# Weighing the values in quarters, with the norm and the cross query moved

## The chip, the cores and the metric

The kernel runs on the 8 cores of one Trainium2 chip, four on each of two dies. Each core computes 4 of the 32 batch entries on its own; nothing is exchanged. A core has TensorE (PE: matmuls; weight loads are a queue of their own, PEld), VectorE (DVE), ScalarE (ACT), GpSimd (POOL) and SyncE (SP, which here only issues DMAs). They run side by side and wait for one another on semaphores. The metric is the time of one launch on the device, in microseconds, of the slowest core.

## What is computed

A transformer block on 32 sequences of 128 tokens with 128 features: self-attention with 16 heads of 8 features, cross-attention to a side input, a gate, and a gated feed-forward layer. Cut to what matters here:

```python
x = rmsnorm(tokens) * (1 + 0.1 * tanh(scale)) + shift
q, k, v = split(x @ qkv_w.T + qkv_b); q, k = rope(q), rope(k)
tokens = tokens + softmax(mask(q @ k.T / sqrt(8))) @ v @ out_w.T + out_b      # self
query = rmsnorm(tokens)
cq, ck, cv = query @ wq.T, rmsnorm(side) @ wk.T, rmsnorm(side) @ wv.T         # + biases
update = softmax(mask(cq @ ck.T / sqrt(8))) @ cv @ mha_out_w.T + mha_out_b    # cross
tokens = tokens + sigmoid([tokens, update] @ gate_w + gate_b) * update
g, val = split(rmsnorm(tokens) @ gu_w.T + gu_b)
out = tokens + silu(g) * val @ down_w.T + down_b
```

## The kernel before

**Units and bursts.** The work of attention is cut into 8 units: units 0 to 3 are the self-attention of batches 0 to 3, units 4 to 7 their cross-attention. A unit has four steps of four heads. For each step TensorE makes two score products: *a*, queries by keys, of which VectorE takes the row maxima (`maxima`), and later *b*, keys by queries with the maximum already taken off, of which ScalarE takes the exponentials (`exps`) into `probs`. A *burst* does two *a* steps of a unit and two *b* steps of a unit further back together, since each uses only 32 of the 128 rows of the array: first one matmul each that writes mask or maximum into the bank (lines 301 and 311, the "mask rows"), then four heads' products (lines 319 and 325). There are 17 bursts; the loop over `k` runs the first 12, the last 5 are written out. In the middle of an odd burst stands the mean square of the tokens (`mean_square`, line 370).

**The gaps between bursts.** What else TensorE has to do stands between bursts, in the order of the code. TensorE takes its instructions strictly in that order, and so do the other engines.

Behind an even burst `k` (from 4 on, `n = (k - 4) // 2`) stands the *short gap*: the out product of batch `n` (`out_product`, line 361), and a side product: the cross keys behind burst 4, the cross values behind burst 6 (line 262), one bias column behind burst 8 (line 366), nothing behind burst 10.

Behind an odd burst stands the *long gap*: `turn_tops` transposes the maxima of a unit (ScalarE copies them to `top_t`, line 703, and the next burst needs that); then `weigh(n + 1, 0)` and `weigh(n + 1, 1)`, the product of `probs` with the values (line 349), in two halves of eight heads. Between the halves `turn_root` (line 376) transposes the reciprocal root of the tokens' mean square, made by GpSimd (line 541), into a bank of PSUM. VectorE multiplies the tokens by it (`keep_norm2`, line 892) and TensorE makes the cross query from the result (`dense`, line 267).

**Weighing.** `weigh(n, r)` waits until the exponentials of both steps of its half are there (`exp_done`), and does two sets `j` of four matmuls; the four of a set lie in four groups of 32 columns of the array and in 32 partitions each of the bank `ps_o`. The heads of a set are every second one of the half. Behind the second half VectorE divides (`divide`: transpose line 870, reciprocal, product, transpose into `att` line 880), and `att` is what the out product or, from unit 4 on, the cross attention's `out_mo` reads.

**Banks.** `take` gives a product one of the two general banks G0 and G1, the one used longer ago, or the bank named by `at`. It lets TensorE wait until the last reader of that bank is done.

**What sets the order.** VectorE's loop does for odd `k`: two maxima, then `keep_norm2`; for even `k`: the division, two maxima, `keep_t1`. ScalarE's loop does two exponentials per burst, and `keep_top` behind those of an odd burst. An even burst needs the second maximum of the odd burst before it (`max_done`), since that bank is written again.

Of the kernel before, what the change touches and what calls it, by code (L numbers as in the profile page):

```python
# [16 lines left out]
B, S, D = 32, 128, 128  # L17
# [45 lines left out]
def wait(eng, sem, value):  # L63
    if value > 0:
        eng.wait_ge(sem, value)


def build(nc, x_tok, x_feat, side_tok, mask, tables, cols, w_early, w_mid, w_late, gu_rows, out):
    with ExitStack() as ctx:
# [99 lines left out]
        def taken(eng, key, first=None):  # L169

            k, _, before, readers = held_at[key]
            eng.wait_ge(emptied[k], before + (first or readers))
# [4 lines left out]
        def of(b, n=1):  # L177
            return slice(b * S, (b + n) * S)
# [33 lines left out]
        def _(pe):  # L212
# [123 lines left out]

            def weigh(n, r):

                ph, b = divmod(n, NB)
                u = n % 2  # L340
                if r == 0:
                    taken(pe, "v" if ph == SELF else "cv")
                    wait(pe, o_taken, n)
                pe.wait_ge(exp_done, NQ * n + 2 * (r + 1))
                for j in range(2):
                    for c in range(4):
                        h = 8 * r + 2 * c + j
                        at = 26 * h - 8 * j
                        mm = pe.matmul(  # L349
                            ps_o[32 * c:32 * c + 32, u * 256:(u + 1) * 256].rearrange(  # L350
                                "p (b r q) -> p r b q", r=2, q=32)[:, r],
                            v_pad[ph][:, b, at:at + 32],
                            probs[:, u, of(h)].rearrange("k (b q) -> k b q", q=32),
                            start=(j == 0), stop=(j == 1))
                if r == 1:
                    mm.then_inc(pv_done, 1)

# [68 lines left out]
            for k in range(BURSTS - 5):  # L426
# [3 lines left out]
                if not even:  # L430
# [5 lines left out]
                    if n >= -1:  # L436
                        weigh(n + 1, 0)
                    if 0 <= n < NB:
                        turn_root(("r2", n), 2, n)
                    if n >= -1:  # L440
                        weigh(n + 1, 1)
                    if 0 <= n < NB:
                        taken(pe, ("r2", n))
                        dense(("cq", n), wm[:, W_CQ, :], norm2[:, of(n)])
                    if k == 3:
# [20 lines left out]
                if k == 8:  # L466
                    pe.wait_ge(wl_s, 16)
                    bias_product("mob", wl[:, W_MO, :], C_CVB)
            burst(12)
            out_mo(0, G0)  # L470
            gate_product(0, G1)
            burst(13)
            turn_tops(6, G0)
            weigh(5, 0)
            squares_3(0, G1)
            weigh(5, 1)
            burst(14)
# [6 lines left out]
            turn_tops(7, G0)  # L484
            weigh(6, 0)
            squares_3(1, G2)
            burst(16)
            weigh(6, 1)
            hidden_units(0, 1, G0)
            root_3(1, G2)  # L490
            weigh(7, 0)
            out_mo(2, B0)
            weigh(7, 1)
            gate_product(2, B1)
# [43 lines left out]
        def _(pool):  # L538
# [85 lines left out]
            for ph in range(2):  # L624
                heads = v_pad[ph][:, :, :].rearrange("t b (n c) -> t (b n) c", c=52)
                pool.memset(heads[:, :, 16:17], 1.0).then_inc(pads_set, 1)
                pool.memset(heads[:, :, 35:36], 1.0).then_inc(pads_set, 1)
            pool.wait_ge(pads_set, 5)
# [209 lines left out]
        def _(dve):  # L838
# [119 lines left out]
            for k in range(BURSTS - 5):  # L958
# [4 lines left out]
                if k == 2:  # L963
                    rope(3)
                for step in a_steps(k):
                    maxima(*step)
                if even and 0 <= n < NB:
                    keep_t1(n)
                if not even and 0 <= n < NB:
                    keep_norm2(n)  # L970
                if k == 0:
# [124 lines left out]
```

## Time and profile before

| | |
|---|---|
| time, median of 3 runs | 87.98 us (87.94 to 88.53) |
| the profiled execution's own time | 88.94 us |
| span of its slowest core, first to last instruction | 87.1 us |
| spans of the 8 cores | 84.8 to 87.1 us |
| busy share of the span: PE, PEld, DVE, ACT, POOL | 88%, 68%, 60%, 52%, 33% |

The times of the profile are counted from the first instruction of the slowest core. A busy share is a mean over stages with different limits, and a matmul's row lasts longer than the step to the next one, since matmuls are pipelined; what an instruction waited for stands in brackets at the end of its row.

### The profile page before, as it was taken

The numbers are of one execution on the slowest core, as the hardware profiler recorded it, in microseconds if no ns is written. First come the engines' busy times: TensorE is split into PE (matmuls) and PEld (weight loads), VectorE is DVE, ScalarE is ACT, GpSimd is POOL, SyncE is SP. The second block draws the span as 40 slices with busy tenths as digits, with TensorE's granted clock in tenths as the row PEclk, the third lists the DMA queues.
The fourth block names the chain that finished last, engine by engine and source line by source line (L and its number), as shares of the span: only waits on it lengthen the run. The fifth ranks groups of instructions, "written<-read, shape, count | busy, mean of one in ns | idle before, by whom it ended". The sixth has DMA issues, their size and how long they took to land.

```text
span 87.1 us, 2711 instructions; the slowest of 8 cores (84.8 to 87.1 us)
## 1 busy us (share of the span) xinstructions
PE 76.9 (88%) x1111; PEld 59.3 (68%) x1111; DVE 52.5 (60%) x132; ACT 45.4 (52%) x116; POOL 28.7 (33%) x63
## 2 busy tenths in 40 slices
PE   3924998799989999999999999798899999999970
PEld 1304595589967567867667567666786869889960
DVE  4510629899756666666857757686711667648340
ACT  2800565668778872773663663863719735521200
POOL 7940032845910223723723722704200300350000
PEclk9999999999999999999999999999999999999999
DMA  1582699700000000000000000000000000100111
GB/s 42 120 101 105 118 289 224 258 32 8 4 8 0 4 8 0 0 8 0 0 0 8 0 4 8 0 0 8 0 0 0 8 0 0 30 0 8 30 30 30
DMA packets 2484, 3.24 MB, mean 37 GB/s; under 512 B 412, under 2 KB 1820, under 8 KB 2472
## 3 DMA queue, kind: packets, MB, share of 16 engines
q1 hardware_dynamic: 2184, 2.99, 12.7%
q10 hardware_dynamic: 288, 0.08, 1.3%
q8 instruction: 9, 0.15, 0.8%
q14 instruction: 3, 0.02, 0.1%
HBM read 2.80 MB, written 0.26 MB: 35 GB/s over the span
## 4 chain that ended last, share of the span: by engine, by line
PE 66%; ACT 12%; DMA 8%; issue 5%; DVE 5%; SPq 0%; DVEq 0%
PE ps_a L319 9%; ACT probs L697 8%; DMA we<-w_early 8%; PE ps_o L349 6%; PE ps_b L325 5%; PE ps_g L256 5%; PE ps_g L399 4%; PE ps_g L319 4%; PE ps_g L267 3%; PE ps_a L301 3%; PE ps_g L413 3%; PE ps_b L399 2%; PE ps_g L262 2%; PE ps_b L311 2%; PE ps_g L247 2%
## 5 line engine op out<-in xcount | busy, mean ns | idle before, releaser
L697 ACT ACTIVATE probs<-ps_b 128x512 f32<-128x512 f32 x30 | 16.7, 596 | 12.2 <-PE ps_b L325 12.2
L325 PE MATMUL ps_b<-by_head,keys 32*128 32x128 f32 x240 | 17.7, 274 | 0.0
L862 DVE TENSOR_REDUCE top<-ps_a 128x4 f32<-128x512 f32 x21 | 13.9, 684 | 5.8 <-PE ps_a L319 3.2
L319 PE MATMUL ps_a<-keys,by_head 32*128 32x128 f32 x168 | 17.0, 275 | 0.0
L325 PEld LDWEIGHTS ps_b<-by_head,keys 32*128 32x128 f32 x240 | 16.2, 186 | 0.0
L319 PEld LDWEIGHTS ps_a<-keys,by_head 32*128 32x128 f32 x168 | 15.7, 186 | 0.2
L349 PE MATMUL ps_o<-probs,v_pad 128*32 128x128 f32 x256 | 10.3, 279 | 0.7 <-ACT probs L697 0.2
L541 POOL TENSOR_TENSOR rt<-ms,minus_half 128x1 f32<-128x1 f32 x8 | 4.4, 552 | 18.4 <-ACT ms L708 18.4
L319 PE MATMUL ps_g<-keys,by_head 32*128 32x128 f32 x72 | 10.1, 274 | 0.0
L319 PEld LDWEIGHTS ps_g<-keys,by_head 32*128 32x128 f32 x72 | 9.3, 186 | 0.1
L349 PEld LDWEIGHTS ps_o<-probs,v_pad 128*32 128x32 f32 x256 | 6.0, 109 | 2.9 <-ACT probs L697 1.8
L591 POOL TENSOR_TENSOR by_head<-cross_q,col 128x512 f32<-128x512 f32 x4 | 4.5, 1126 | 10.0 <-ACT cross_q L690 10.0
L862 DVE TENSOR_REDUCE top<-ps_g 128x4 f32<-128x512 f32 x9 | 6.2, 686 | 2.4 <-PE ps_a L319 2.4
L311 PE MATMUL ps_b<-top_t,ones_mask 32*128 32x512 bf16 x30 | 7.2, 384 | 0.4
L232 PE MATMUL ps_b<-warm 128*128 128x512 bf16 x13 | 5.7, 593 | 1.3 <-POOL warm L609 1.3
L301 PE MATMUL ps_a<-ones_mask,pick 32*128 32x512 bf16 x21 | 6.1, 383 | 0.5 <-ACT by_head L685 0.4
L256 PEld LDWEIGHTS ps_g<-xm,we 128*128 128x128 f32 x32 | 5.3, 258 | 1.6 <-issue 1.5
L256 PE MATMUL ps_g<-xm,we 128*128 128x128 f32 x32 | 5.9, 350 | 0.6 <-ACT xm L671 0.6
L870 DVE STREAM_TRANSPOSE turned<-ps_o 128x256 f32<-128x256 f32 x8 | 3.6, 450 | 4.4 <-PE ps_o L349 4.4
L703 ACT ACTIVATE top_t<-ps_g 128x512 bf16<-128x512 bf16 x8 | 4.8, 603 | 1.1 <-PE ps_g L334 1.1
L545 POOL TENSOR_TENSOR rt<-ms,minus_half 128x2 f32<-128x2 f32 (+1 forms) x3 | 2.4, 813 | 8.0 <-ACT ms L741 7.1
L605 POOL CAST top_part<-top 128x16 bf16<-128x16 f32 x8 | 2.0, 254 | 9.1 <-DVE top L862 8.7
(174 smaller groups left out, 162.1 us busy)
## 6 DMA issues: line engine op xcount, KB each, us to landing
wl<-w_late SPq DMA_DIRECT2D x1, 960.0 KB, 7.3
x_in<-x_tok SPq DMA_DIRECT2D x2, 128.0 KB, 2.3
we<-w_early SPq DMA_DIRECT2D x1, 256.0 KB, 5.7
s_in<-side_tok SPq DMA_DIRECT2D x1, 256.0 KB, 3.4
wm<-w_mid SPq DMA_DIRECT2D x1, 256.0 KB, 4.0
x_t<-x_feat SPq DMA_DIRECT2D x1, 256.0 KB, 4.7
out<-result SPq DMA_DIRECT2D x4, 64.0 KB, 1.6
we<-w_early SPq DMA_DIRECT2D x1, 128.0 KB, 6.6
```

What stands on the lines that cost most here:

```text
L232: pe.matmul(ps_b[k % 2][:, :], warm[:, 0:128], warm[:, :], start=True, stop=True)
L256: mm = pe.matmul(to[:, of(i)], we[:, w, :], xm[:, of(b)], start=True, stop=True)
L301: pe.matmul(bank_of_a(n, j)[:, :].rearrange("q (h k) -> q h k", h=HT), pick[rows, :], ones_mask[rows, of(b)].unsqueeze(1).to_broadcast([QU ...
L311: pe.matmul(bank_of_b(n, j)[:, :], ones_mask[rows, of(b)], top_t[rows, n % 2, :], start=True, stop=False)
L319: mm = pe.matmul(bank_of_a(n, j)[:, of(h)], by_head[ph][rows, b, h, :], keys[ph][rows, of(b)], start=False, stop=h == HT - 1)
L325: mm = pe.matmul(bank_of_b(n, j)[:, of(h)], keys[ph][rows, of(b)], by_head[ph][rows, b, h, :], start=False, stop=h == HT - 1)
L349: mm = pe.matmul(ps_o[32 * c:32 * c + 32, u * 256:(u + 1) * 256].rearrange("p (b r q) -> p r b q", r=2, q=32)[:, r], v_pad[ph][:, b, at:at ...
L399: mm = pe.matmul(to[:, of(j)], wl[:, at + j, :], norm3[:, of(b)], start=False, stop=j == CH - 1)
L591: pool.tensor_tensor(by_head[CROSS][:, b, :, :], cross_q[:, of(b)].unsqueeze(1).to_broadcast([D, HT, S]), col[:, C_HEAD:C_HEAD + HT].unsqu ...
L697: act.activation(probs[:, n % 2, j * HT * S:(j + 1) * HT * S], bank_of_b(n, j)[:, :], ACT.Exp, scale=SCALE).then_inc(exp_done, 1)
L703: act.activation(top_t[:, n % 2, :], src[:, :].bitcast(BF16)[:, 0:HT * S], ACT.Copy).then_inc(taken_sem(("top", n)), 1)
L862: dve.tensor_reduce(top[:, n, HT * j:HT * (j + 1)], bank_of_a(n, j)[:, :].rearrange("p (h k) -> p h k", h=HT), AX.X, ALU.max, negate=True) ...
```

## The change

1. `weigh` works in quarters: one step of four heads each, with its own wait for that step's exponential. A set `j` now takes four heads next to each other, so that a quarter needs one step alone. The rows of the two output weights (`kept`, on the host) and the places of the ones columns in `v_pad` (two memsets per attention on GpSimd) follow the new order of heads.
2. Quarter 0 of the units 1 to 4 is moved out of the long gap into the short gap before it, behind the side product and ahead of the next burst's mask rows. Quarter 1 stays in front of `turn_root`, quarters 2 and 3 behind it. The other weighings keep their places and only wait per quarter.
3. `keep_norm2` on VectorE moves between the two maxima of an odd burst.
4. The cross query goes into the bank that held the turned root, not the one used longest ago.

```diff
-            def weigh(n, r):
+            def weigh(n, first, last=None):
                 ph, b = divmod(n, NB)
                 u = n % 2
-                if r == 0:
-                    taken(pe, "v" if ph == SELF else "cv")
-                    wait(pe, o_taken, n)
-                pe.wait_ge(exp_done, NQ * n + 2 * (r + 1))
-                for j in range(2):
-                    for c in range(4):
-                        h = 8 * r + 2 * c + j
+                for i in range(first, (first if last is None else last) + 1):
+                    if i == 0:
+                        taken(pe, "v" if ph == SELF else "cv")
+                        wait(pe, o_taken, n)
+                    pe.wait_ge(exp_done, NQ * n + i + 1)
+                    r, j = divmod(i, 2)
+                    for c in range(HT):
+                        h = HT * i + c
                         at = 26 * h - 8 * j
...
-                if r == 1:
-                    mm.then_inc(pv_done, 1)
+                    if i == NQ - 1:
+                        mm.then_inc(pv_done, 1)
...
                     if n >= -1:
-                        weigh(n + 1, 0)
+                        weigh(n + 1, 0 if n < 0 else 1, 1)
                     if 0 <= n < NB:
                         turn_root(("r2", n), 2, n)
                     if n >= -1:
-                        weigh(n + 1, 1)
+                        weigh(n + 1, 2, 3)
                     if 0 <= n < NB:
                         taken(pe, ("r2", n))
-                        dense(("cq", n), wm[:, W_CQ, :], norm2[:, of(n)])
+                        dense(("cq", n), wm[:, W_CQ, :], norm2[:, of(n)], 1, held_at[("r2", n)][0])
...
                     bias_product("mob", wl[:, W_MO, :], C_CVB)
+                if n >= 0:
+                    weigh(n + 1, 0)
             burst(12)
...
-            weigh(5, 0)
+            weigh(5, 0, 1)
             squares_3(0, G1)
-            weigh(5, 1)
+            weigh(5, 2, 3)
...
-                heads = v_pad[ph][:, :, :].rearrange("t b (n c) -> t (b n) c", c=52)
-                pool.memset(heads[:, :, 16:17], 1.0).then_inc(pads_set, 1)
-                pool.memset(heads[:, :, 35:36], 1.0).then_inc(pads_set, 1)
+                heads = v_pad[ph][:, :, :].rearrange("t b (r j c w) -> t (b r) j c w", j=2, c=HT, w=26)
+                pool.memset(heads[:, :, 0, :, 16:17], 1.0).then_inc(pads_set, 1)
+                pool.memset(heads[:, :, 1, :, 9:10], 1.0).then_inc(pads_set, 1)
...
-                for step in a_steps(k):
+                for i, step in enumerate(a_steps(k)):
                     maxima(*step)
+                    if i == 0 and not even and 0 <= n < NB:
+                        keep_norm2(n)
                 if even and 0 <= n < NB:
                     keep_t1(n)
-                if not even and 0 <= n < NB:
-                    keep_norm2(n)
...
-    kept = np.arange(D).reshape(2, 4, 2, HD).transpose(1, 0, 2, 3).reshape(-1)
+    kept = np.arange(D).reshape(2, 2, 4, HD).transpose(2, 0, 1, 3).reshape(-1)
```

TensorE's order in the short gap behind burst 8, up to the last mask row of burst 9 (L361 and L363 are the out product, L366 and L368 the bias column, L349 and L351 the weighing). Before:

```order
L361 MATMUL ps_g<-att,wm 128x128 [waits att_set,bank1_emptied]
L366 MATMUL ps_g<-col,wl 128x1 [waits bank0_emptied,late_loaded]
L301 MATMUL ps_g<-ones_mask,pick 128x512 [waits max_done,cross_heads_masked,bank0_emptied]
L301 MATMUL ps_a<-ones_mask,pick 128x512 [waits max_done]
L311 MATMUL ps_b<-top_t,ones_mask 128x512 [waits exp_done] x2
```

And of the changed kernel:

```order
L363 MATMUL ps_g<-att,wm 128x128 [waits att_set,bank1_emptied]
L368 MATMUL ps_g<-col,wl 128x1 [waits bank0_emptied,late_loaded]
L351 MATMUL ps_o<-probs,v_pad 32x4x32 [waits exp_done,o_taken,bank1_emptied]
L351 MATMUL ps_o<-probs,v_pad 32x4x32 x3
L301 MATMUL ps_g<-ones_mask,pick 128x512 [waits max_done,cross_heads_masked,bank0_emptied]
L301 MATMUL ps_a<-ones_mask,pick 128x512 [waits max_done]
L311 MATMUL ps_b<-top_t,ones_mask 128x512 [waits exp_done] x2
```

Four of the weighing's matmuls, with a wait for one exponential, now stand ahead of the mask rows.

TensorE's order in the long gap behind burst 9, up to burst 10 (L334 turns the maxima, L376 and L378 turn the root, L267 is the cross query). Before:

```order
L334 MATMUL ps_g<-eye_b,top_part 128x128 [waits top_split,bank0_emptied]
L334 MATMUL ps_g<-eye_b,top_part 128x128 x3
L349 MATMUL ps_o<-probs,v_pad 32x4x32 [waits exp_done,o_taken,bank1_emptied]
L349 MATMUL ps_o<-probs,v_pad 32x4x32 x7
L376 MATMUL ps_g<-eye,rt 128x128 [waits root2_set,bank1_emptied]
L349 MATMUL ps_o<-probs,v_pad 32x4x32 [waits exp_done]
L349 MATMUL ps_o<-probs,v_pad 32x4x32 x7
L267 MATMUL ps_g<-norm,wm 128x128 [waits bank0_emptied,bank1_emptied]
L301 MATMUL ps_a<-ones_mask,pick 128x512 [waits max_done,bank0_emptied]
L301 MATMUL ps_g<-ones_mask,pick 128x512 [waits max_done]
```

And of the changed kernel:

```order
L334 MATMUL ps_g<-eye_b,top_part 128x128 [waits top_split,bank0_emptied]
L334 MATMUL ps_g<-eye_b,top_part 128x128 x3
L351 MATMUL ps_o<-probs,v_pad 32x4x32 [waits exp_done]
L351 MATMUL ps_o<-probs,v_pad 32x4x32 x3
L378 MATMUL ps_g<-eye,rt 128x128 [waits root2_set,bank1_emptied]
L351 MATMUL ps_o<-probs,v_pad 32x4x32 [waits exp_done]
L351 MATMUL ps_o<-probs,v_pad 32x4x32 x3
L351 MATMUL ps_o<-probs,v_pad 32x4x32 [waits exp_done]
L351 MATMUL ps_o<-probs,v_pad 32x4x32 x3
L267 MATMUL ps_g<-norm,wm 128x128 [waits bank1_emptied]
L301 MATMUL ps_a<-ones_mask,pick 128x512 [waits max_done,bank0_emptied]
L301 MATMUL ps_g<-ones_mask,pick 128x512 [waits max_done]
```

Ahead of the root stand four matmuls instead of eight, behind it two quarters with a wait each, and the query no longer waits for the bank of the turned maxima.

VectorE's order for burst 9 and the start of burst 10 (L862 and L866 are the maxima, L892 and L896 the norm, L870 and L874 the first step of the division). Before:

```order
L862 TENSOR_REDUCE top<-ps_g 128x4 [waits a_done]
L862 TENSOR_REDUCE top<-ps_a 128x4 [waits a_done]
L892 SCALAR_TENSOR_TENSOR norm<-t,col,ps_g 128x128 [waits bank1_filled]
L870 STREAM_TRANSPOSE turned<-ps_o 128x256 [waits pv_done]
L873 RECIPROCAL inverse<-turned 128x16 [waits o_taken]
```

And of the changed kernel:

```order
L866 TENSOR_REDUCE top<-ps_g 128x4 [waits a_done]
L896 SCALAR_TENSOR_TENSOR norm<-t,col,ps_g 128x128 [waits bank1_filled]
L866 TENSOR_REDUCE top<-ps_a 128x4 [waits a_done]
L874 STREAM_TRANSPOSE turned<-ps_o 128x256 [waits pv_done]
L877 RECIPROCAL inverse<-turned 128x16 [waits o_taken]
```

The norm, which waits for the turned root, is now ahead of the second maximum.

## Rows read from the trace of the kernel before

**Rows 1.** The page: span; chain by engine; costliest group (count, busy us, mean ns).

```profile
span 87.1 us, 2711 instructions; the slowest of 8 cores (84.8 to 87.1 us)
...
PE 66%; ACT 12%; DMA 8%; issue 5%; DVE 5%; SPq 0%; DVEq 0%
...
L697 ACT ACTIVATE probs<-ps_b 128x512 f32<-128x512 f32 x30 | 16.7, 596 | 12.2 <-PE ps_b L325 12.2
```

**Rows 2.** Table by stretch: length, busy us per engine (instructions), granted clock, DMA.

```profile
34.74:36.02 1.28, 1.28 (x14) 1.16 (x11) 1.24 (x3) 1.09 (x2) 1.17 (x2) 1.00 0.00 0
...
41.34:42.61 1.27, 1.18 (x13) 0.68 (x9) 1.23 (x3) 1.09 (x2) 1.03 (x2) 1.00 0.00 0
...
44.34:46.64 2.30, 2.22 (x43) 1.41 (x40) 1.82 (x4) 1.58 (x3) 0.34 (x1) 1.00 0.02 7
```

**Rows 3.** Timeline, short gap behind burst 8: start, us, engine, line [idle before <- releaser].

```profile
41.47 1.09 ACT L697 ACTIVATE probs<-ps_b 128x512 f32<-128x512 f32 x2 [0.92 <-PE ps_b L325]
...
41.85 0.39 PE L301 MATMUL ps_g<-ones_mask,pick 32*128 32x512 bf16 x1
...
42.60 0.09 PEld L311 LDWEIGHTS ps_b<-top_t,ones_mask 32*128 32x128 bf16 x1 [0.39 <-ACT probs L697]
```

**Rows 4.** Timeline, short gap behind burst 6.

```profile
35.03 1.06 PE L262 MATMUL ps_g<-wm,side_t 128*128 128x128 f32 x8
...
36.02 0.39 PE L301 MATMUL ps_a<-ones_mask,pick 32*128 32x512 bf16 x1
```

**Rows 5.** Timeline, long gap behind burst 9.

```profile
44.13 0.55 POOL L541 TENSOR_TENSOR rt<-ms,minus_half 128x1 f32<-128x1 f32 x1 [0.79 <-ACT ms L708]
...
44.51 1.09 ACT L697 ACTIVATE probs<-ps_b 128x512 f32<-128x512 f32 x2 [0.46 <-PE ps_b L325]
44.66 0.65 PE L349 MATMUL ps_o<-probs,v_pad 128*32 128x128 f32 x16
45.03 0.68 DVE L862 TENSOR_REDUCE top<-ps_a 128x4 f32<-128x512 f32 x1
45.24 0.32 PE L376 MATMUL ps_g<-eye,rt 128*128 128x128 f32 x1
45.48 0.61 ACT L703 ACTIVATE top_t<-ps_g 128x512 bf16<-128x512 bf16 x1
45.63 0.34 DVE L892 SCALAR_TENSOR_TENSOR norm<-t,col,ps_g 128x128 f32<-128x128 f32 x1
45.65 0.38 PEld L349 LDWEIGHTS ps_o<-probs,v_pad 128*32 128x32 f32 x16 [0.27 <-ACT probs L697]
46.23 0.48 PE L267 MATMUL ps_g<-norm,wm 128*128 128x128 f32 x2
46.36 0.45 DVE L870 STREAM_TRANSPOSE turned<-ps_o 128x256 f32<-128x256 f32 x1 [0.39 <-PE ps_o L349]
46.64 0.38 PE L301 MATMUL ps_a<-ones_mask,pick 32*128 32x512 bf16 x1
```

**Rows 6.** Timeline, end of the division and the out product behind burst 10.

```profile
47.46 0.31 DVE L880 STREAM_TRANSPOSE att<-quotient 128x128 f32<-128x128 f32 x1
...
47.91 0.46 PE L361 MATMUL ps_g<-att,wm 128*128 128x128 f32 x2
```

**Rows 7.** Timeline, weighing of unit 0 behind burst 3.

```profile
25.73 0.65 PE L349 MATMUL ps_o<-probs,v_pad 128*32 128x128 f32 x16 [0.24 <-ACT probs L697]
26.31 0.66 PE L247 MATMUL ps_g<-eye,s_n 128*128 128x128 f32 x4
```

**Rows 8.** Timeline, second half of unit 5, burst 14 and the next out product.

```profile
58.77 0.38 PEld L349 LDWEIGHTS ps_o<-probs,v_pad 128*32 128x32 f32 x16 [0.19 <-ACT probs L697]
...
59.34 0.39 PE L301 MATMUL ps_a<-ones_mask,pick 32*128 32x512 bf16 x2
...
60.94 0.49 PE L267 MATMUL ps_g<-att,wl 128*128 128x128 f32 x2 [0.31 <-DVE att L880]
```

**Rows 9.** Timeline, GpSimd behind the memsets of `v_pad`.

```profile
12.40 0.70 POOL L545 TENSOR_TENSOR rt<-ms,minus_half 128x2 f32<-128x2 f32 x1 [7.07 <-ACT ms L741]
```

More of the change, by code:

```diff
@@ L484, in _ @@
             turn_tops(7, G0)
-            weigh(6, 0)
+            weigh(6, 0, 1)
             squares_3(1, G2)
             burst(16)
-            weigh(6, 1)
+            weigh(6, 2, 3)
             hidden_units(0, 1, G0)
             root_3(1, G2)
-            weigh(7, 0)
+            weigh(7, 0, 1)
             out_mo(2, B0)
-            weigh(7, 1)
+            weigh(7, 2, 3)
             gate_product(2, B1)
```

## The prediction

> **What bounds the kernel now.** I read the page first: the span, and the chain that ended last by engine [rows 1]. Two thirds of that chain are TensorE and an eighth is ScalarE. So TensorE sets the pace in most stretches, and ScalarE's exponentials do so somewhere; the reader is to see in the next views where. The table by stage [rows 2] cuts one period of the loop (two bursts, 6.6 us) at its gaps. The short gap behind an even burst lasts 1.28 us where it carries a side product of eight matmuls (burst 6) and 1.27 us where it carries one column (burst 8). One and the same length with so different a load means that something other than TensorE ends the light one. The long gap behind an odd burst lasts 2.30 us. The granted clock is 1.00 in all three, so it plays no part.
>
> The timeline says what ends each. In the light short gap TensorE is at the next burst's mask rows by 41.85, but the burst needs the bank that the second exponential frees: ScalarE works on two from 41.47 for 1.09 us, and the last mask row goes out at 42.60, its weight loader having waited 0.39 us for them [rows 3]. In the loaded short gap the side product runs from 35.03 to about 36.0 and the mask rows follow at 36.02 [rows 4]; TensorE has no time to spare there. In the long gap the second half of the weighing waits for the fourth exponential: two start at 44.51, end at 45.60, and the half starts at 45.65 after 0.27 us of idle weight loader [rows 5]. The hand-over from ScalarE to TensorE is thus 0.05 us. Behind the half stand the cross query (46.23) and the next burst (46.64), so they wait for it too. The first weighing of all (unit 0) and that of unit 5 show the same wait, at 25.73 and 58.77 [rows 7, 8].
>
> **The change, part by part.** *Quarters.* A half of the weighing takes 0.58 us from its start to the next instruction (45.65 to 46.23). A quarter is half of its matmuls in the same order, so I take 0.29 us. Below that it can hardly go; above, a quarter alone may pay its own end: a half's busy time of 0.65 less 0.29, 0.36 us.
>
> *First quarter into the short gap.* In the light one (behind bursts 8 and 10) the first exponential ends at 41.47 + 0.60 [rows 1, 3] = 42.07, so the quarter runs from 42.12 to 42.41. Behind it on TensorE's queue now stand the burst's mask rows, and DVE's maxima and the next exponentials wait for that burst. But the last mask row still waits until 42.60, so 0.19 us are left over, and the quarter costs nothing. In the loaded one (behind bursts 4 and 6) it has no cover and costs its 0.29 us; the next burst starts that much later.
>
> *The long gap with three quarters left.* Times of burst 9. One quarter runs at 44.66 to 44.95, where now a half runs [rows 5]. The root is then turned at 44.95, not 45.24; GpSimd has it ready at 44.13 + 0.55 = 44.68. VectorE follows 0.39 us after the turn now (45.63), when it is also busy until about then, so that is an upper end; the norm runs 45.34 to 45.68. The third quarter of the unit needs only the third exponential (44.51 + 0.60 = 45.11) and is over before the fourth. The last one starts at 45.65 as now, but only 0.29 us of weighing are left: the cross query starts at 45.94, 0.29 us earlier.
>
> *Norm between the maxima; the bank.* Both keep the query from losing that again. In the old place the norm would start behind the second maximum at 45.63 and end at 45.97, so the place is worth 0.08 us. In its old bank the query would also wait for ScalarE to empty the turned tops, 45.48 + 0.61 + 0.05 = 46.14; the bank is worth 0.20 us. The price is the second maximum. It now follows the norm: start between 45.61 (VectorE starts a row about 0.07 us before the one ahead ends: 45.03 + 0.68 against 45.63) and 45.68, end 46.29 to 46.36, at TensorE 46.34 to 46.41. TensorE reaches the burst at 45.94 + 0.41 = 46.35. So a long gap gains 0.23 to 0.29 us, and the margin is nil: this is the step with the least room. I take 0.28, as VectorE's rows overlap in the trace.
>
> *What is late next.* The division also waits for VectorE: 46.24 to 46.36 instead of 46.36 now [rows 5]. Its end follows 1.41 us later (47.46 + 0.31 [rows 6]), while the burst in front of the out product ends 0.28 us earlier, so the product would wait: 46.24 + 1.41 + 0.05 = 47.70 against 47.91 - 0.28 = 47.63 gives 0.07 us, the late end 0.19. In a light short gap that is covered, since the quarter behind it waits for an exponential anyway. In the loaded one behind burst 6 it is not; I count 0.07. The late division could also hold the next maxima, which now start on the burst's end, by up to 0.08 us; I take 0, by the same overlap.
>
> *Unit 0* (behind burst 3): the third quarter fits (but for 0.05 us) into what is now 0.24 us of idle TensorE, so only a quarter is left at 25.73 and everything behind it, from the turn of the side input at 26.31 on, gains 26.31 - (25.73 + 0.29) = 0.29 [rows 7]. *Unit 5*: the loader's 0.19 us of waiting [rows 8] take most of a quarter, and the division behind it, for which the next out product waits 0.31 us at 60.94, comes that much earlier: 0.17. *GpSimd's four memsets* get another pattern; they stand in front of 7.07 us of idle GpSimd [rows 9]: nothing; without that cover the norm of the second pair of inputs would wait for them. The rows of the weights are reordered on the host.
>
> **The sum.** Unit 0: 0.29 won. Bursts 4 to 7 (loaded): twice 0.29 lost and 0.28 won back, and 0.07 for the late division: 0.09 lost. Bursts 8 to 11 (light): twice 0.28 won, 0.56. Unit 5: 0.17 won; the tail from 61 us on, mostly a row of TensorE's work, moves as a whole. 0.29 - 0.09 + 0.56 + 0.17 = 0.93. The profiled run took 88.94 us, 87.1 of it span and 1.84 around it, which the change doesn't touch: 88.0. It is 0.96 above the median of the runs, 87.98; off that median the forecast is 87.05 us, 1.06% faster. Both ends: at best 0.29 + 0.58 + 0.19 = 1.06, 86.9; at worst, with a quarter at 0.36 (0.36 won, first rival) and the second maximum and the division at their late ends (0.06 twice and 0.12), 0.12, 87.9.
>
> **Rivals.**
> *A quarter pays for its own boundary.* The quarter costs 0.36, so unit 0 and the light periods gain 0.58 - 0.36 = 0.22 each, the loaded ones lose 0.36 - 0.22 = 0.14 each, unit 5 gains 0.58 + 0.19 - 0.72 = 0.05: 0.66 - 0.28 + 0.05, less the 0.07 of the division, is 0.36: 87.6 us. For it: one more switch of array shape per period. Against it: burst 14 starts 0.57 us after a half [rows 8], the cross query 0.58 after one, whatever shape follows. The Trainium skill, TensorEngine Tiling (Array Packing), section Key Properties, says that changing the tiling mode drains TensorE; by that rule the first quarter, which stands between a full-array product and the 32-row bursts, adds such a drain, and the sum would be that of this rival. The trace here bears it out for none of these two followers.
>
> *The turned root doesn't come forward.* If the root's turn stays at 45.24 (a quarter in front of it as long as a half, or the root itself late by over 0.2 us), the norm is at 45.63 to 45.97, the second maximum at 46.65, and the next burst starts at 46.70, 0.06 later than now. Then the light periods lose 0.06 each, the loaded ones 0.29 + 0.06 each, and the division 0.07: 0.89 lost against 0.46 won at units 0 and 5, 88.4 us. It is the only step that turns the sign. The point: four long gaps carry the delay, so the 0.93 is gone when the norm comes 0.23 us later than I have it. Against it: GpSimd's 44.68.
>
> *Only the ends gain.* If the late division and the maxima take all that the light periods win, 0.46 less the loaded periods' 0.1 to 0.3 is left: 87.7 us. For it: the nil margin above; against it: VectorE's rows overlap.
>
> *The change doesn't do what it says*: the wait for the fourth exponential would have to move on to something equally late. The turned tops (46.14) and the second maximum are the candidates, and both come before 46.4. This is part of the one above.
>
> **Chances.** Forecast (0.7 to 1.1 won): 0.58. Boundary cost: 0.20. Only the ends: 0.14. Late root: 0.08. The likeliest gives 87.05 us. The range reaches from 86.7 (the best sum, and 0.2 for the spread of the runs, 87.94 to 88.53) to 87.8, which leaves out the late root and part of the third. About 1%, 0.88 us, is what a measurement of this kernel can tell from no change. The forecast lies just beyond that, so of its 0.58 I give 0.47 to over 1% faster, with nothing from the others; a few hundredths for more: 0.49. Slower by over 1% needs 88.86, past the late root's 88.4: 0.04. The rest, 0.47, is within 1%.
>
> **What the profile of the changed kernel would show.** Right: in the light short gap the burst's last mask row still ends the gap, 1.27 us long; the loaded gap 1.57; the long gap 2.01 to 2.07 with the query 0.29 after the start of the last quarter; the norm about 0.39 after the root's turn; the first out product behind burst 10 about 0.5 us earlier relative to that of burst 4 than now. Wrong: a last mask row later than 1.26 us into the light gap (boundary), a burst that waits for VectorE's maximum beyond 0.06 us (norm), an out product of burst 6 or 8 that waits for the division by over 0.2. It fails as a whole if the exponentials no longer end the long gap.

## The result and the profile after

| | before | changed |
|---|---|---|
| median of 4 runs each, us | 88.14 (87.94 to 88.53) | 90.85 (90.60 to 90.88) |
| the profiled execution's own time | 88.94 | 90.82 |
| span of its slowest core | 87.1 | 88.9 |

The ratio is 1.0296, with a 95% interval of 1.0252 to 1.034: the changed kernel is slower by 2.7 us. 87.05 was forecast. Ratios, here and below, leave out slow runs (one die behind the other at a lower clock, or over 1.5% above the kernel's fastest run), so they can differ a little from the quotient of two medians.

The page of the changed kernel answers to [rows 1]: span, chain by engine, and two groups of part 5 (count, busy us, mean ns of one, idle before).

```profile
span 88.9 us, 2711 instructions; the slowest of 8 cores (87.9 to 88.9 us)
...
PE 60%; DVE 21%; DMA 7%; ACT 5%; issue 3%; SPq 1%; DVEq 0%
...
L595 POOL TENSOR_TENSOR by_head<-cross_q,col 128x512 f32<-128x512 f32 x4 | 4.2, 1038 | 9.2 <-ACT cross_q L694 9.2
...
L879 DVE TENSOR_TENSOR quotient<-turned,inverse 128x128 f32<-128x128 f32 x8 | 5.9, 737 | 0.3
```

ScalarE's share of the chain fell from 12% to 5%, the way the change meant it to. VectorE's rose from 5% to 21%, and one of its groups has grown: the division's product `quotient`. In the kernel before, the groups by line say

```profile
L591 POOL TENSOR_TENSOR by_head<-cross_q,col 128x512 f32<-128x512 f32 x4 | 4.5, 1126 | 10.0 <-ACT cross_q L690 10.0
...
L875 DVE TENSOR_TENSOR quotient<-turned,inverse 128x128 f32<-128x128 f32 x8 | 2.3, 291 | 0.3
```

It is the same instruction on the same data, a mean of 291 ns then and of 737 ns now. GpSimd's masking of the cross query, which spreads the query over the heads, moved the other way, from 1126 to 1038 ns. The timeline of the changed kernel, from the long gap behind burst 9 to the next out product, answers to [rows 5, 6] and shows them side by side (rows between these are left out, not always with a mark):

```profile
45.49 1.09 ACT L701 ACTIVATE probs<-ps_b 128x512 f32<-128x512 f32 x2 [0.46 <-PE ps_b L325]
45.65 0.43 PE L351 MATMUL ps_o<-probs,v_pad 128*32 128x128 f32 x8
46.01 0.32 PE L378 MATMUL ps_g<-eye,rt 128*128 128x128 f32 x1
46.37 0.35 DVE L896 SCALAR_TENSOR_TENSOR norm<-t,col,ps_g 128x128 f32<-128x128 f32 x1 [0.27 <-PE ps_g L378]
46.63 0.16 PEld L351 LDWEIGHTS ps_o<-probs,v_pad 128*32 128x32 f32 x8 [0.21 <-ACT probs L701]
46.64 0.68 DVE L866 TENSOR_REDUCE top<-ps_a 128x4 f32<-128x512 f32 x1
46.99 0.49 PE L267 MATMUL ps_g<-norm,wm 128*128 128x128 f32 x2
47.24 0.44 DVE L874 STREAM_TRANSPOSE turned<-ps_o 128x256 f32<-128x256 f32 x1
47.41 0.39 PE L301 MATMUL ps_a<-ones_mask,pick 32*128 32x512 bf16 x1
...
47.96 1.04 POOL L595 TENSOR_TENSOR by_head<-cross_q,col 128x512 f32<-128x512 f32 x1 [2.30 <-ACT cross_q L694]
...
48.00 1.15 DVE L879 TENSOR_TENSOR quotient<-turned,inverse 128x128 f32<-128x128 f32 x1
...
49.18 0.31 DVE L884 STREAM_TRANSPOSE att<-quotient 128x128 f32<-128x128 f32 x1
...
49.64 0.46 PE L363 MATMUL ps_g<-att,wm 128*128 128x128 f32 x2 [0.95 <-DVE att L884]
```

Masking starts at 47.96, the quotient 0.04 us behind it, and the quotient then takes 1.15 us. The out product waits 0.95 us for the division; before, its row shows no wait. The same two rows in the timeline of before:

```profile
47.13 0.29 DVE L875 TENSOR_TENSOR quotient<-turned,inverse 128x128 f32<-128x128 f32 x1
...
47.19 1.13 POOL L591 TENSOR_TENSOR by_head<-cross_q,col 128x512 f32<-128x512 f32 x1 [2.52 <-ACT cross_q L690]
```

There the quotient was ahead by 0.06 us, took 0.29 us, and the masking paid 0.09. All four divisions that meet a masking (units 1 to 4) read 1.15 us now, and 0.29 before.

The table by stretch (length, then busy us of PE, PEld, DVE, ACT, POOL with their counts, clock, DMA) gives the loaded short gap behind burst 6, the light one behind burst 8, the long gap behind burst 9, and burst 10 up to the out product; the first three answer to [rows 2]:

```profile
34.98:36.62 1.64, 1.64 (x18) 1.32 (x19) 1.28 (x3) 0.58 (x3) 0.66 (x3) 1.00 0.00 0
42.68:43.54 0.86, 0.86 (x12) 0.65 (x13) 0.86 (x2) 0.25 (x1) 0.03 (x1) 1.00 0.00 0
45.33:47.41 2.08, 2.08 (x35) 1.13 (x32) 1.73 (x4) 1.57 (x3) 0.33 (x1) 1.00 0.00 0
47.41:49.64 2.23, 1.29 (x37) 1.10 (x37) 2.13 (x5) 1.20 (x3) 1.49 (x3) 1.00 0.03 7
```

The long gap became 0.22 us shorter, where 0.23 to 0.29 was forecast. Burst 10, 1.27 us before (46.64 to 47.91 [rows 5, 6]), is 2.23 us, of which TensorE is busy 1.29.

### The profile page after: what moved, and what is told of

It is laid out like the page before. It is cut to its first block, busy times and chain, and to the rows that moved or that the text cites. A ratio compares the mean times of both kernels' runs of the same rounds, so it can differ in the third digit from the quotient of the medians.

```text
span 88.9 us, 2711 instructions; the slowest of 8 cores (87.9 to 88.9 us)
## 1 busy us (share of the span) xinstructions
PE 76.7 (86%) x1111; PEld 58.6 (66%) x1111; DVE 55.6 (62%) x132; ACT 45.3 (51%) x116; POOL 28.5 (32%) x63
## 4 chain that ended last, share of the span: by engine, by line
PE 60%; DVE 21%; DMA 7%; ACT 5%; issue 3%; SPq 1%; DVEq 0%
PE ps_o L351 7%; DMA eye<-tables 7%; PE ps_a L319 7%; DVE quotient L879 6%; PE ps_g L256 4%; DVE top L866 4%; PE ps_g L401 4%; PE ps_g L415 3%; PE ps_b L325 3%; PE ps_g L334 3%; PE ps_a L301 3%; PE ps_b L401 2%; PE ps_g L262 2%; DVE turned L874 2%; PE ps_g L267 2%
## 5 line engine op out<-in xcount | busy, mean ns | idle before, releaser
L866 DVE TENSOR_REDUCE top<-ps_a 128x4 f32<-128x512 f32 x21 | 13.9, 679 | 6.4 <-PE ps_a L319 3.3
L325 PE MATMUL ps_b<-by_head,keys 32*128 32x128 f32 x240 | 17.2, 274 | 0.0
L351 PE MATMUL ps_o<-probs,v_pad 128*32 128x128 f32 x256 | 11.8, 282 | 0.0
L351 PEld LDWEIGHTS ps_o<-probs,v_pad 128*32 128x32 f32 x256 | 5.5, 108 | 3.8 <-ACT probs L701 1.1
L866 DVE TENSOR_REDUCE top<-ps_g 128x4 f32<-128x512 f32 x9 | 6.1, 676 | 2.0 <-PE ps_a L319 2.0
L595 POOL TENSOR_TENSOR by_head<-cross_q,col 128x512 f32<-128x512 f32 x4 | 4.2, 1038 | 9.2 <-ACT cross_q L694 9.2
L311 PE MATMUL ps_b<-top_t,ones_mask 32*128 32x512 bf16 x30 | 6.4, 385 | 0.2
L879 DVE TENSOR_TENSOR quotient<-turned,inverse 128x128 f32<-128x128 f32 x8 | 5.9, 737 | 0.3
L874 DVE STREAM_TRANSPOSE turned<-ps_o 128x256 f32<-128x256 f32 x8 | 3.6, 445 | 2.4 <-PE ps_o L351 2.4
```

The costliest lines, as they stand in the source:

```text
L311: pe.matmul(bank_of_b(n, j)[:, :], ones_mask[rows, of(b)], top_t[rows, n % 2, :], start=True, stop=False)
L325: mm = pe.matmul(bank_of_b(n, j)[:, of(h)], keys[ph][rows, of(b)], by_head[ph][rows, b, h, :], start=False, stop=h == HT - 1)
L351: mm = pe.matmul(ps_o[32 * c:32 * c + 32, u * 256:(u + 1) * 256].rearrange("p (b r q) -> p r b q", r=2, q=32)[:, r], v_pad[ph][:, b, at:at ...
L866: dve.tensor_reduce(top[:, n, HT * j:HT * (j + 1)], bank_of_a(n, j)[:, :].rearrange("p (h k) -> p h k", h=HT), AX.X, ALU.max, negate=True) ...
L874: dve.transpose(turned[:, u, :], ps_o[:, u * 256:(u + 1) * 256]).then_inc(o_taken, 1)
L879: dve.tensor_tensor(quotient[:, u, :].rearrange("p (n j d) -> p n j d", j=2, d=HD), blocks[:, :, 0:16].rearrange("p n (j d) -> p n j d", j=2),
```

## The experiments

**The theories.** One: the masking and the quotient exclude each other (the expectations call it the port theory, after a port that VectorE and GpSimd would share), and whichever starts first lets the other wait; the change turned their order round. The rival (the order theory): what the change itself does on TensorE and in VectorE's order costs the time (more and shorter groups of matmuls, the loaded gap, the late norm), and the long quotient only goes along with it. The first wants the loss to vanish when the order alone is put back, and to appear in the kernel before when the order alone is turned. The table shows the step from one out product to the next in each kernel's profile, in us; the two steps from burst 4 to 8 have the side product ("loaded"), the two from 8 to 12 don't ("light"), the last holds unit 5.

| kernel | 4 to 6 | 6 to 8 | 8 to 10 | 10 to 12 | 12 to 14 | ratio of the times to before, 95% |
|---|---|---|---|---|---|---|
| before | 6.63 | 6.60 | 6.57 | 6.52 | 6.51 | |
| changed | 7.69 | 7.70 | 6.96 | 6.87 | 6.32 | 1.0296 (1.0252 to 1.034) |
| e1, order put back | 6.84 | 6.83 | 6.36 | 6.26 | 6.39 | 0.9954 (0.992 to 0.9989) |
| e4, norm back | 6.76 | 6.80 | 6.43 | 6.44 | 6.46 | 0.9959 (0.9928 to 0.9991) |
| e5, bank back | 6.87 | 6.91 | 6.55 | 6.55 | 6.46 | 1.0038 (1.0003 to 1.0072) |
| e7, both back | 6.87 | 6.91 | 6.55 | 6.55 | 6.46 | 1.0042 (1.0004 to 1.0079) |
| e6, e1 with light quarters only | 6.72 | 6.71 | 6.20 | 6.26 | 6.40 | 0.9951 (0.9903 to 0.9999) |
| e9, e6 with light norm only | 6.47 | 6.44 | 6.48 | 6.25 | 6.41 | 0.9881 (0.9841 to 0.992) |

**e1: the order put back by one wait.** The changed kernel, with one line more on GpSimd:

```diff
                 taken(pool, ("cq", b))
+                pool.wait_ge(quotient_set, b + 2)
                 pool.tensor_tensor(by_head[CROSS][:, b, :, :], ...
```

> The changed kernel, with one wait more: GpSimd's masking of the cross query (the product with the head columns) waits until VectorE has written the quotient of the division that runs at the same time (from unit 1 on). Nothing is left out. Port theory: in the changed kernel the masking starts 0.04 us before the quotient, the two exclude each other, and the quotient lasts 1.15 us in place of 0.29 in four divisions; that alone makes the kernel slow. With the wait the quotient is 0.29 again, the out products no longer wait 0.9 us for the division, and the time falls from 90.85 to 87.3 to 87.8 (below the kernel before, by what the forecast had, less 0.07 us for each quarter, which takes 0.36 in place of 0.29). Order theory: the quarters in the short gap and the norm ahead of the second maximum make TensorE and VectorE late, and the long quotient is only a sign of it, hidden behind other waits; then the time stays at 90.3 to 91.

Measured: 87.84 us, beside 88.12 for the kernel before. Its timeline, behind burst 5:

```profile
32.66 0.29 DVE L880 TENSOR_TENSOR quotient<-turned,inverse 128x128 f32<-128x128 f32 x1
...
33.10 1.04 POOL L596 TENSOR_TENSOR by_head<-cross_q,col 128x512 f32<-128x512 f32 x1 [2.76 <-DVE quotient L880]
```

The quotient is back at 0.29 us, the masking at its own 1.04, and 3.0 us are gone, although one more wait stands in the program. The quarters and the moved norm are all still there, so the rival falls as the cause of the loss.

**e2: the same wait in the kernel before.**

```diff
                 taken(pool, ("cq", b))
+                pool.wait_ge(quotient_set, b + 2)
```

> The kernel before with the wait of GpSimd's masking for the quotient alone. There the quotient starts 0.06 us ahead of the masking already. Port theory: the masking starts about 0.3 us later, lasts 1.04 in place of 1.13, has 0.5 us to spare until burst 7, 9 and 11 need it, and the time stays at 88.0 to 88.3. If masking that is late costs by itself, 88.5 and more.

Measured: 88.22 us against 88.08, ratio 1.0033 (1.0003 to 1.0064). The wait by itself wins nothing, it rather costs 0.3%; in e1 it only undoes the turned order.

**e3 and e8: the order turned in the kernel before.** e3 puts one idle reciprocal ahead of the quotient's wait, for units 1 to 4:

```diff
                 dve.reciprocal(inverse[:, u, :, :], blocks[:, :, 16:18]).then_inc(inverse_set, 1)
+                if 1 <= n <= 4:
+                    dve.reciprocal(idle[:, :, :], blocks[:, :, 16:18])
                 dve.wait_ge(inverse_set, n + 1)
```

> The kernel before, with one reciprocal of 128x16 more on VectorE (into a tile that nobody reads) ahead of the quotient in the divisions of units 1 to 4. It moves the quotient from 0.06 us before the start of GpSimd's masking to about 0.15 us behind it. Port theory: the quotient then lasts about 1 us in these four divisions and the kernel before gets slower by 2 to 3 us, 90 to 91. Order theory: about 0.2 us of VectorE's time in four divisions that have 0.09 us to spare, at most 0.5 us, 88.0 to 88.6.

Measured: 88.17 us, ratio 1.0002 (0.9965 to 1.0039). It decides nothing, for it moved nothing: the idle reciprocal lay inside the time in which the quotient waits for `inverse` anyway, and in its profile the quotient still starts 0.06 us before the masking (33.34 and 33.40). e8 puts two of them behind that wait:

```diff
                 dve.wait_ge(inverse_set, n + 1)
+                if 1 <= n <= 4:
+                    for i in range(2):
+                        dve.reciprocal(idle[:, i, :, :], blocks[:, :, 16:18])
                 dve.tensor_tensor(quotient[:, u, :].rearrange("p (n j d) -> p n j d", j=2, d=HD),
```

> The kernel before, with two reciprocals of 128x16 (into a tile that nobody reads) directly ahead of the quotient in the divisions of units 1 to 4, this time behind the quotient's own wait, so that they do move it: to about 0.2 us behind the start of GpSimd's masking. Port theory: the quotient lasts about 1.1 us in these four divisions, the masking 1.04, and the time is 89.5 to 91. Order theory: the division is 0.25 us later and no more, 88.1 to 88.8.

Measured: 92.38 us as the median of four runs (91.15 to 93.57), ratio 1.0424 (1.0334 to 1.0514). Its timeline behind burst 5:

```profile
32.93 0.36 DVE L878 RECIPROCAL idle<-turned 128x16 f32<-128x16 f32 x2
...
32.99 1.04 POOL L592 TENSOR_TENSOR by_head<-cross_q,col 128x512 f32<-128x512 f32 x1 [2.50 <-ACT cross_q L691]
...
33.21 0.97 DVE L879 TENSOR_TENSOR quotient<-turned,inverse 128x128 f32<-128x128 f32 x1
...
34.67 0.46 PE L362 MATMUL ps_g<-att,wm 128*128 128x128 f32 x2 [0.94 <-DVE att L884]
```

No quarter and no moved norm is in this kernel, and the out product waits the same 0.94 us. The two reciprocals take 0.36 us together, and the masking beside them keeps its 1.04: it is the quotient that it excludes. The reciprocals themselves delay the quotient by 0.28 us, four times 0.28 is 1.1, and more than that is lost: on core 7, whose granted clock stays at 1.00, the steps from burst 4 to 12 take 7.58, 7.56, 7.18 and 7.09 us, together 3.09 more than before. The pattern is that of the changed kernel against e1: each loaded step loses nearly 1, each light one about 0.6. On the profiled core the step from burst 8 to 10 took 8.48 us, 1.30 more than on core 7: there the granted clock was 0.50, the level of 1.2 GHz, from 44.3 to 47.7 us, behind two out products that had each left TensorE idle for 0.94 us. Such a stretch lies within these steps on four of the eight cores (0, 1, 3 and 6), and so adds to the time of this kernel; in the profiles of before and changed it does on none.

**e4, e5, e7: which part turned the order.** The changed kernel with the norm behind both maxima again (e4), with the query in its old bank again (e5), with both (e7):

```diff
-                    if i == 0 and not even and 0 <= n < NB:
-                        keep_norm2(n)
...
+                if not even and 0 <= n < NB:
+                    keep_norm2(n)
```

> The changed kernel with the norm back behind the second maximum (quarters and bank stay). The cross query then starts about 0.1 us later and the division about 0.2 us earlier than in the changed kernel, so the quotient should start ahead of the masking by 0.05 to 0.2 us. Port theory: the quotient is 0.29 again and the time is 87.5 to 88.1. Order theory, if the late second maximum is the cause: also back to about 88; if the quarters are: 90 and more.

```diff
-                        dense(("cq", n), wm[:, W_CQ, :], norm2[:, of(n)], 1, held_at[("r2", n)][0])
+                        dense(("cq", n), wm[:, W_CQ, :], norm2[:, of(n)])
```

> The changed kernel with the cross query back in the bank used longest ago (quarters and the norm between the maxima stay). The query then waits for ScalarE to empty the turned maxima, about 0.15 us later than in the changed kernel, and so does the masking on GpSimd, while the division keeps its time. Port theory: the quotient starts about 0.1 us ahead of the masking, is 0.29 long, and the time is 87.9 to 88.5. Order theory: the late second maximum and the quarters are as they were in the changed kernel, and the query is later still: 90.8 or more.

> The quarters alone: the changed kernel with the norm behind the second maximum and the cross query in the bank used longest ago, no wait added. The query then waits for ScalarE to empty the turned maxima, as in the run with the bank alone taken back. Port theory: the masking starts 0.1 to 0.3 us behind the quotient, no exclusion, and the time is 88.1 to 88.6, as the query gains nothing in the light periods and the quarter costs its 0.36 us in the loaded ones. Order theory (quarters): 90 and more.

Measured: 87.87, 88.52 and 88.39 us. Quotient and masking behind burst 5, in the timeline of e4:

```profile
33.21 0.29 DVE L879 TENSOR_TENSOR quotient<-turned,inverse 128x128 f32<-128x128 f32 x1
...
33.36 1.04 POOL L595 TENSOR_TENSOR by_head<-cross_q,col 128x512 f32<-128x512 f32 x1 [2.37 <-ACT cross_q L694]
```

and of e5:

```profile
33.35 0.29 DVE L879 TENSOR_TENSOR quotient<-turned,inverse 128x128 f32<-128x128 f32 x1
...
33.51 1.04 POOL L595 TENSOR_TENSOR by_head<-cross_q,col 128x512 f32<-128x512 f32 x1 [2.48 <-ACT cross_q L694]
```

In each the quotient leads, by 0.15 and 0.16 us (0.26 in e7), and the collision is gone. (e5 and e7 stay 0.4% above before: without the bank the light steps win nothing, and the loaded ones lose 0.24 and 0.31.) So neither part collides alone: the bank brings the query forward, the norm pushes the second maximum, and with it the division behind it, back. Before, the query started 0.13 us ahead of the division's first transpose (46.23 and 46.36 [rows 5]); in the changed kernel it is 0.25 (46.99 and 47.24). Those 0.12 us are more than the lead of 0.06.

**e6, e9, e10: keep only what pays.** In e1 the loaded steps still lose 0.2 us each and the light ones win 0.2. e6 is e1 with the first quarter moved only where the gap is light:

```diff
-                        weigh(n + 1, 0 if n < 0 else 1, 1)
+                        weigh(n + 1, 0 if n < 2 else 1, 1)
...
-                if n >= 0:
+                if n >= 2:
                     weigh(n + 1, 0)
```

> The changed kernel with the wait of GpSimd's masking for the quotient, and with the first quarter moved only into the two light short gaps (behind bursts 8 and 10); behind bursts 4 and 6 it stays in the long gap. Nothing is left out. With the wait alone the periods of the loaded gaps became 6.84 and 6.83 us (6.63 and 6.60 before) and those of the light ones 6.36 and 6.26 (6.57 and 6.52). If the quarter of 0.36 us in a gap that TensorE fills is what the loaded periods lose, they come back to 6.5 to 6.65 and the time is 0.3 to 0.5 us below that of the run with the wait alone: 87.3 to 87.6. If the loaded periods lose by something else (the norm ahead of the second maximum, the late division), they stay near 6.8 and so does the time, 87.8.

Measured: 87.65 us, with loaded steps of 6.72 and 6.71, between the two outcomes that were expected. In a longer comparison, as e10, it took 87.39 us, ratio 0.9906 (0.9878 to 0.9934), slightly better than expected for it.

> The run with the first quarter only in the light gaps and the added wait once more, with five rounds, beside its variant on the same chip. The same time as there within 0.2 us: 87.45 to 87.85, a ratio to the kernel before of 0.992 to 0.997.

In e6's timeline the out product behind burst 6 still waits for the division, by 0.24 us: the quarter is out of the loaded gap, but the norm between the maxima now makes the division later than in e1:

```profile
34.20 0.46 PE L363 MATMUL ps_g<-att,wm 128*128 128x128 f32 x2 [0.24 <-DVE att L885]
```

e9 therefore also moves the norm only there (`2 <= n` between the maxima, `n < 2` behind them):

```diff
-                    if i == 0 and not even and 0 <= n < NB:
+                    if i == 0 and not even and 2 <= n < NB:
                         keep_norm2(n)
...
+                if not even and 0 <= n < 2:
+                    keep_norm2(n)
```

> As the run with the first quarter moved only into the light gaps and the added wait, and the norm stands between the maxima only behind bursts 9 and 11; behind bursts 5 and 7 it is back behind the second maximum. Nothing is left out. In that run the loaded periods were 6.73 and 6.70 us against 6.63 and 6.60 in the kernel before. If the late division (its first step waits for the second maximum, which waits for the norm) is what they still lose, they come to 6.5 to 6.65 and the time is 0.1 to 0.25 us below the other run of this call, 87.3 to 87.5; the light periods stay at 6.2 and 6.26. If it is the quarters, each with an end of its own, they stay at 6.7 and the times are equal.

Measured: 87.20 us beside 88.21, ratio 0.9881 (0.9841 to 0.992). It beats both kernels, by 1.2% and 4%; its 0.19 us against e10, which ran beside it, are not clear of the noise (the two intervals overlap). Its table by stretch (loaded short gap behind burst 4, long gap behind burst 5, burst 6, long gap behind burst 9):

```profile
26.75:28.03 1.28, 1.28 (x8) 0.52 (x6) 1.18 (x2) 1.09 (x3) 0.00 (x0) 1.00 0.00 0
29.80:31.96 2.16, 2.16 (x43) 1.41 (x39) 1.84 (x4) 1.57 (x3) 0.35 (x1) 1.00 0.03 8
31.96:33.22 1.26, 1.26 (x38) 1.11 (x37) 1.01 (x4) 0.37 (x1) 0.35 (x1) 1.00 0.00 0
42.68:44.77 2.09, 2.09 (x37) 1.14 (x34) 1.73 (x4) 1.57 (x3) 0.34 (x1) 1.00 0.03 8
```

The loaded gap is what it was (1.28), its long gap is shorter than before (2.16; 31.16 to 33.47, 2.31, in the kernel before) by the finer waits and the bank, and burst 6 lasts 1.26, where it was 1.52 in e6. One expectation missed: the step from burst 8 to 10 is 6.48 and not 6.20 as in e6. There the gap behind burst 8 grew from 0.97 (40.91 to 41.88 in e6) to 1.25 us (39.66 to 40.91 in e9). It ends on exponentials that now start later against the out product, since the burst before it is shorter; so of the two loaded gains of 0.25 and 0.27 the second is lost again.

## Why the prediction was wrong

**What bounds the kernel: held.** The fourth exponential ended the long gap, with TensorE 0.05 us behind it (45.49 + 1.09 = 46.58, the last quarter's loads at 46.63), and ScalarE's share of the chain fell, to 7% in e1, where nothing collides. In the changed kernel itself the chain passes by that wait: it runs from the turned root over the norm, the second maximum and the division to the out product.

**The long gap, the norm, the second maximum: held, but for 0.01 us.** 2.08 us (forecast 2.01 to 2.07), the norm 0.36 after the root's turn (0.39), and the burst behind the second maximum is not held up: in the timeline TensorE reaches it at 46.99 + 0.41 = 47.40 and starts it at 47.41. "The margin is nil" was a fair reading.

**The quarter: mis-sized.** The term was 0.29, with 0.36 as its upper end; a lone quarter takes 0.36 in all three places. Long gap: 45.65 to 46.01. Short gaps of the changed kernel:

```profile
28.57 0.43 PE L351 MATMUL ps_o<-probs,v_pad 128*32 128x128 f32 x8
28.93 0.39 PE L301 MATMUL ps_a<-ones_mask,pick 32*128 32x512 bf16 x2
...
43.18 0.43 PE L351 MATMUL ps_o<-probs,v_pad 128*32 128x128 f32 x8
...
43.54 0.39 PE L301 MATMUL ps_g<-ones_mask,pick 32*128 32x512 bf16 x1
```

A half takes 0.58 [rows 5], so its second quarter adds 0.22 and the first pays the boundary. That is the first rival's mechanism. The rule of the Trainium skill that the prediction cites with it (TensorEngine Tiling (Array Packing), section Key Properties: a change of tiling mode drains TensorE) is compatible with the 0.07, but no run here separates it from another fixed cost.

**What is late next: the step that failed.** It said that the division starts at 46.24 to 46.36 and that "its end follows 1.41 us later". The start held: it is 1.91 us into the long gap (45.33 to 47.24), and 46.24 is 1.90 into that of before. The 1.41 was read from one execution and carried over as if it belonged to the division; it held only while the quotient led a masking that started 0.06 us behind it. With that lead gone it is 47.24 to 49.49, 2.25 us, four times; with the order put back (e1) it is 1.40 (45.09 to 46.49). Nothing in the prediction named the masking, although the change brings its input forward, and the overlap was there to read: before, the masking started 0.06 us behind the quotient and stood at 1126 ns (that 1040 is its own time only e2 shows). The Trainium skill, SBUF — State Buffer, section Who interferes with whom, states the rule: a VectorE instruction with two SBUF inputs contends with a GpSimd instruction that reads SBUF, and "Issue order, not op shape, decides who blocks." The trace agrees: 0.29 against 1.15 us for one quotient, with the order turned by 0.10 us. The runs show the exclusion and that the order decides it; that a port is what the two share, no run shows. Of the signs named in advance, "an out product of burst 6 or 8 that waits for the division by over 0.2" was the one that came, at 0.94.

A smaller term of the same step was mis-sized too. It took 0.05 us, ScalarE's hand-over to TensorE, from the division's end to the out product. The rows say 0.14 to 0.15: 47.46 + 0.31 = 47.77 to 47.91 in the kernel before [rows 6], and 49.18 + 0.31 = 49.49 to 49.64 in the changed kernel, where TensorE stood idle. So the division ended bursts 6, 8 and 10 already before: they last 1.27 us, where burst 4, with an early division, lasts 1.22 (26.89 to 28.11), and so do bursts 6, 8 and 10 in e4, e5 and e7, within 0.01. With 0.15 the prediction's own sum gives a wait of 0.17 in place of 0.07; in e1 these bursts last 1.38, 0.16 beyond 1.22.

**How it adds up.** e1 holds all that the change does, without the collision. Unit 0 wins 0.22 (from the turn of the maxima of burst 3 to the next out product: 24.53 to 28.11 before, 23.25 to 26.61 in e1; forecast 0.29), the light steps 0.21 and 0.26 (0.28 each), unit 5 0.12 (0.17). The loaded steps lose 0.21 and 0.23, where 0.09 was forecast for the two together: the short gap grows by 0.36, and burst 6 by 0.11 (1.38 against 1.27), since the later division ends it; the long gap gives 0.23 back. The sum is 0.37 won; e1's ratio makes it 0.41 of the 88.12 of before. The first rival's sum was 0.36, so without the collision that rival would have come near. The closeness is in part luck: its gains at unit 0 and in the light steps (0.22 each) hold, but it had 0.35 lost in the loaded steps, where 0.44 is, and 0.05 won at unit 5, where 0.12 is. The collision then adds 1.15 - 0.29 = 0.86 to each of four divisions. In the loaded steps it stays (7.69 - 6.84 = 0.85, and 0.87). In the light ones about 0.6 stays: the burst in front of the out product is longer, so the exponentials are over sooner in the gap behind it, which shrinks from 1.13 us in e1 (40.28 to 41.41) to 0.86. Together 0.85 + 0.87 + 0.60 + 0.61 = 2.93, of the 3.0 between the two medians.

**The other rivals.** The late root did not come: the norm follows the turn as forecast. "Only the ends gain" had the place right, the late division, but priced it as a delay of 0.07 to 0.19 and not as a longer instruction. The rival of the other sign was sought where something starts later; what came was an instruction that became four times as long.

## What to carry to other kernels

A duration in a trace belongs to an instruction and to what ran beside it. When a change moves the start of a VectorE instruction with two SBUF inputs, or of a GpSimd instruction that reads SBUF, list the pairs of such instructions that overlap before, with the lead of the first, and ask whether the change is larger than the lead; here 0.06 us of lead hid 0.86 us. A semaphore that fixes the order makes the result independent of such a margin, and a move that pays only where its gap has slack is to be made only there.

## What the runs showed of the hardware

The exclusion is not of the whole rows. In the changed kernel the quotient ends 0.15 us after the masking does (48.00 + 1.15 = 49.15, 47.96 + 1.04 = 49.00), and in e8 also (33.21 + 0.97 = 34.18, 32.99 + 1.04 = 34.03), though alone it takes 0.29: about half of a row of 0.29 us still overlaps the other instruction. The other way round the masking, starting 0.06 us behind a quotient of 0.29, became only 0.09 longer, and at 0.15 us behind it (e4) it keeps its 1.04. So the same pair costs 0.09 us in one order and 0.86 in the other, and the short instruction should go first. Not every VectorE instruction waits: in the kernel before, the transpose into `att`, which reads one tile, lies wholly beside the masking (47.46 to 47.77, within 47.19 to 48.32) and takes 0.31 us, as it does in the changed kernel with the masking over. In the profile the wait counts as busy time of the instruction that waits, with no idle time and no releaser ahead of it; it shows only in the length of that row and in the mean of its group.
